# A folded block evicted once in fp32 and projected on two 64-row halves of TensorE, in place of fp16 high and low parts

**Profile.** How to read it: one execution, slowest core, us unless ns; L and a number is a source line. 1 busy time by engine, 2 the same in 40 slices (tenths; PEclk the granted TensorE clock), 3 DMA queues, 4 the chain that set the end, 5 groups by cost and what they waited for, 6 DMA issues and landing times.

```text
span 678.4 us, 18707 instructions
## 1 busy us (share of the span) xinstructions
PE 501.2 (74%) x7303; PEld 381.5 (56%) x7303; DVE 488.6 (72%) x943; ACT 389.6 (57%) x969; POOL 428.0 (63%) x466
## 2 busy tenths in 40 slices
PE   0461076869797978888689969895979598988765
PEld 0341064638484847675566647583848385746444
DVE  3846459797969795888687858886878859877700
ACT  1026255666666765684667657674667666847512
POOL 5878877777777777777767777577757773000000
PEclk9986577798989897998798979797988979978988
DMA  5711011212122211212121212121212121000000
GB/s 133 284 33 20 17 34 28 44 38 44 37 41 40 45 37 38 46 37 44 33 49 27 52 27 54 21 54 29 45 30 46 36 40 24 16 7 16 7 19 2
DMA packets 34054, 28.47 MB, mean 42 GB/s; under 512 B 13466, under 2 KB 26675, under 8 KB 33459
## 3 DMA queue, kind: packets, MB, share of 16 engines
q0 software_dynamic: 13312, 13.66, 11.4%
q1 hardware_dynamic: 20660, 13.55, 7.0%
HBM read 21.88 MB, written 0.01 MB: 32 GB/s over the span
## 4 chain that ended last, share of the span: by engine, by line
POOL 24%; issue 19%; DVE 19%; PE 14%; SPq 12%; ACT 8%; DMA 4%; DVEq 0%; ACTq 0%; POOLq 0%
POOL emb L343 23%; SPq L300 12%; DVE folded L836 4%; DMA pairs<-gram_s 3%; PE bank L504 3%; PE bank L402 2%; DVE var L844 2%; DVE gram_s L809 2%; PE bank L484 2%; ACT folded L614 2%; ACT square L634 2%; DVE emb_n L828 2%; DVE var L818 2%; DVE rstd L860 1%; PE bank L467 1%
## 5 line engine op out<-in xcount | busy, mean ns | idle before, releaser
L343 POOL DMA_INDIRECT emb<-in_table,rows_id x416 | 418.4, 1006 | 122.6 <-issue 120.8
L844 DVE TENSOR_REDUCE var<-square 128x16 f32<-128x512 f32 x128 | 86.2, 673 | 57.1 <-ACT square L634 55.7
L836 DVE TENSOR_TENSOR folded<-bank,folded 64x512 f16<-64x512 f32 x128 | 88.3, 690 | 41.0 <-ACT folded L614 32.7
L577 ACT ACTIVATE std<-var,eps 128x16 f32<-128x16 f32 (+1 forms) x160 | 48.2, 302 | 97.9 <-DVE var L844 81.7
L634 ACT ACTIVATE square<-bank 128x512 f32<-128x512 f32 x128 | 75.7, 592 | 43.0 <-PE bank L453 35.9
L467 PEld LDWEIGHTS bank<-tt 128*32 128x32 f32 x4096 | 50.5, 118 | 86.1 <-issue 76.8
L467 PE MATMUL bank<-tt 128*32 128x34 f32 x4096 | 65.2, 208 | 44.8 <-issue 31.2
L436 PEld LDWEIGHTS bank<-fold_w,emb_n 128*128 128x128 f32 x512 | 85.6, 201 | 17.4 <-DVE emb_n L828 8.2
L862 DVE TENSOR_TENSOR tt<-bank,rstd 128x512 f32<-128x512 f32 x128 | 88.5, 692 | 4.4
L436 PE MATMUL bank<-fold_w,emb_n 128*128 128x192 f32 (+4 forms) x512 | 87.0, 315 | 5.0 <-DVE emb_n L828 4.7
L614 ACT ACTIVATE folded<-bank 64x512 f16<-64x512 f32 x128 | 76.1, 595 | 17.7 <-PE bank L436 16.7
(11 more groups left out here) (131 smaller groups left out, 926.4 us busy)
## 6 DMA issues: line engine op xcount, KB each, us to landing
emb<-in_table,rows_id POOLq DMA_INDIRECT x416
pairs<-gram_s SPq DMA_DIRECT2D x256, 20.0 KB
dense_in<-in_dense_t SPq DMA_DIRECT2D x16, 128.0 KB, 3.3
tt<-in_dense_t SPq DMA_DIRECT2D x1, 2048.0 KB, 16.8
wl_sb<-in_wl SPq DMA_DIRECT2D x1, 1280.0 KB, 7.9
w_sb<-in_w SPq DMA_DIRECT2D x1, 1280.0 KB, 9.9
w_sb<-in_w SPq DMA_DIRECT2D x1, 512.0 KB, 11.7
ids_all<-in_ids SPq DMA_DIRECT2D x1, 208.0 KB, 2.4
```

The lines of the kernel that those rows point to most:

```text
L343: pool.indirect_dma_start(emb[n][:, k, h, :], None, table[:, :], bass.IndirectOffsetOnAxis(ap=rows_id[n][:, 2 * k + h:2 * k + h + 1], axis=0),
L836: low = dve.tensor_tensor(folded[D:P, h, m, :], fold_bank[h * D:(h + 1) * D, :], folded[0:D, h, m, :], ALU.subtract)
L844: dve.tensor_reduce(var2[s % 2][:], square[s % 2][:], AX.X, ALU.add).then_inc(var_done, 1)
```

**Timings so far.**

| what | value |
|---|---|
| time, median of 3 (lowest, highest) | 680.5 us (672.27, 681.1) |
| profiled execution, span | 678.4 us (its only time) |
| mean granted TensorE clock | 0.882 |
| busy: TensorE, VectorE, ScalarE, GpSimd | 501.2, 488.6, 389.6, 428.0 us |
| gathers by GpSimd, 416 | 418.4 us busy, 1006 ns each |
| fold evictions on ScalarE, 128 of 64x512 | 76.1 us, 595 ns each |
| fp16 copies `folded_b<-folded` on ScalarE, 64 of 64x1024 | 66.7 us, 1043 ns each |
| squares on ScalarE, 128 of 128x512 | 75.7 us, 592 ns each |

**Computes.**

```python
# 2048 samples, 26 embedding rows of 64 each, and 256 dense features
x = layer_norm(dense_t @ Wd.T, gd, bd)                   # one row of 128 per sample
y = layer_norm(einsum('bnd,ed->bne', e, Ws), gs, bs)     # 26 rows of 64 -> 26 rows of 128
y = einsum('bne,pn->bep', y, Wsi)                        # 26 rows -> 32 projected rows
y = swapaxes(layer_norm(y, gsi, bsi), 1, 2)
T = concatenate([x[:, None, :], y], axis=1)              # 33 rows of 128
Z = einsum('bnd,bmd->bnm', T, T)                         # gram matrix, strict lower triangle kept
out = layer_norm(Zflat @ Wl.T, gl, bl)                   # 512 wide, the first 384 kept
h = relu(concatenate([out, dense_t], 1) @ W_top1 + b_top1)
h = relu(h @ W_top2 + b_top2)
result = h @ W_top3
```

**Change tried.** ScalarE evicts a fold bank once, all 128 partitions, in fp32. Each half of the partitions is then the operand of one fp32 matmul on 64 rows of the array, with the weight on the same rows (it is there twice). The bias comes from a separate fp16 matmul on the same 64 rows, mostly zeros, with three rows filled. One call now projects both blocks of a pair, in even slots, and waits until both banks are free. The copies to `folded_b` and VectorE's subtraction are gone.

```diff
-        folded = sb("folded", [P, 2, NF, BS * PR], F16)
-        folded_b = sb("folded_b", [D + 3, 2, NF, BS * PR], F16)
+        folded = sb("folded", [P, NF, BS * PR])
+        bias_e, bias_q = sb("bias_e", [P, E], F16), sb("bias_q", [P, BS * PR], F16)
...
                 for h in range(2):
-                    sp.dma_start(folded_b[D + row:D + row + 1, h, :, :],
-                                 wsum_parts[:, v, :].unsqueeze(1).broadcast_to([1, NF, BS * PR])).then_inc(s_bias, 16)
+                    at = h * D + row
+                    sp.dma_start(bias_e[at:at + 1, :], bs_parts[:, u, :]).then_inc(s_bias, 16)
+                    sp.dma_start(bias_q[at:at + 1, :], wsum_parts[:, v, :]).then_inc(s_bias, 16)
...
-            def project(i, s):
-                m, h = divmod(s, 2)
+            def project(i, m):
                 pe.wait_ge(fold_out, count(i, 1, NF, m + 1))
-                pe.wait_ge(fold_again, count(i, 1, NF, m + 1))
-                await_(pe, norm_done, count(i, 1, BLOCKS, s - 1))
-                y = y_bank[s % 2][:]
-                pe.matmul(y, wg_hi[:], folded[:, h, m, :], start=True, stop=False)
-                pe.matmul(y, wg_lo[:], folded_b[:, h, m, :], start=False, stop=True).then_inc(y_done, 1)
+                await_(pe, norm_done, count(i, 1, BLOCKS, 2 * m))
+                halves = [slice(h * D, (h + 1) * D) for h in range(2)]
+                for h, rows in enumerate(halves):
+                    pe.matmul(y_bank[h][:], wg_sb[rows, :], folded[rows, m, :], start=True, stop=False)
+                for h, rows in enumerate(halves):
+                    pe.matmul(y_bank[h][:], bias_e[rows, :], bias_q[rows, :], start=False,
+                              stop=True).then_inc(y_done, 1)
...
-                    if c:
-                        project(i, s)
+                    if c and s % 2 == 0:
+                        project(i, s // 2)
...
             def fold_up(i, m):
                 act.wait_ge(fold_done, count(i, 1 if m else 0, NF, m + 1))
-                for h in range(2):
-                    high = act.activation(folded[0:D, h, m, :], fold_bank[h * D:(h + 1) * D, :], ACT.Copy)
-                high.then_inc(fold_high, 1)
-            def fold_repeat(i, m):
-                act.wait_ge(fold_high, count(i, 1 if m else 0, NF, m + 1))
-                act.activation(folded_b[0:D, :, m, :], folded[0:D, :, m, :], ACT.Copy).then_inc(fold_again, 1)
+                act.activation(folded[:, m, :], fold_bank[:], ACT.Copy).then_inc(fold_out, 1)
...
-            def fold_rest(i, m):
-                dve.wait_ge(fold_high, count(i, 1 if m else 0, NF, m + 1))
-                for h in range(2):
-                    low = dve.tensor_tensor(folded[D:P, h, m, :], fold_bank[h * D:(h + 1) * D, :],
-                                            folded[0:D, h, m, :], ALU.subtract)
-                low.then_inc(fold_out, 1)
```

More of the change, by code:

```diff
@@ L133, in build_tower @@
         gram_w = sb("gram_w", [P, P])
-        wg_hi = sb("wg_hi", [P, E], F16)
-        wg_lo = sb("wg_lo", [D + 3, E], F16)
+        bias_e, bias_q = sb("bias_e", [P, E], F16), sb("bias_q", [P, BS * PR], F16)
         bs_row = sb("bs_row", [1, E])
@@ L224, in build_tower @@
         fold_done, fold_out = sem("fold_done"), sem("fold_out")
-        fold_high, fold_again = sem("fold_high"), sem("fold_again")
         y_done, sq_done, var_done, std_done, rstd_done, norm_done, gram_done = (
@@ L275, in _ @@
             for row, (u, v) in enumerate([(0, 0), (0, 1), (1, 0)]):
-                sp.dma_start(wg_lo[D + row:D + row + 1, :], bs_parts[:, u, :]).then_inc(s_bias, 16)
                 for h in range(2):
-                    sp.dma_start(folded_b[D + row:D + row + 1, h, :, :],
-                                 wsum_parts[:, v, :].unsqueeze(1).broadcast_to([1, NF, BS * PR])).then_inc(s_bias, 16)
+                    at = h * D + row
+                    sp.dma_start(bias_e[at:at + 1, :], bs_parts[:, u, :]).then_inc(s_bias, 16)
+                    sp.dma_start(bias_q[at:at + 1, :], wsum_parts[:, v, :]).then_inc(s_bias, 16)
             def held(value):
@@ L382, in _ @@
             pe.wait_ge(s_fold_ready, 1)
-            pe.wait_ge(s_bias, 144)
+            pe.wait_ge(s_bias, 192)
             pe.wait_ge(s_wd_ready, 1)
@@ L665, in step @@
                         sqrt(std3[:], var3[:], 1.0 / O, z_std, eps_z)
-                    if a and s == 7:
-                        fold_repeat(i, 0)
                     if c:
@@ L680, in step @@
                             x_root(i)
-                    if c and s in FOLD_SLOT:
-                        fold_repeat(i, FOLD_SLOT.index(s) + 1)
                     if a and s == VAR_SLOT[0]:
@@ L738, in _ @@
             dve.memset(ones[:], 1.0)
+            dve.memset(bias_e[:], 0.0)
+            dve.memset(bias_q[:], 0.0)
             dve.memset(tt[0][:, :, PR + 1:TC], 1.0)
@@ L760, in _ @@
             dve.tensor_copy(bs_parts[:, 0, :], bs_row[:])
-            dve.tensor_copy(wg_hi[:], wg_sb[:])
             link(dve.tensor_copy(wsum_parts[:, 0, :], wsum))
             dve.tensor_tensor(bs_parts[:, 1, :], bs_row[:], bs_parts[:, 0, :], ALU.subtract)
-            dve.tensor_tensor(wg_lo[0:D, :], wg_sb[0:D, :], wg_hi[0:D, :], ALU.subtract)
             dve.tensor_tensor(wsum_parts[:, 1, :], wsum, wsum_parts[:, 0, :], ALU.subtract).then_inc(s_parts, 1)
@@ L844, in step @@
                         dve.tensor_reduce(var2[s % 2][:], square[s % 2][:], AX.X, ALU.add).then_inc(var_done, 1)
-                    if c and s in FOLD_SLOT:
-                        fold_rest(i, FOLD_SLOT.index(s) + 1)
                     if a and s == VAR_SLOT[0]:
@@ L891, in step @@
                         gram_pick(i, 1, (4, 6).index(s))
-                    if a and s == 6:
-                        fold_rest(i, 0)
                     if (a, c)[VAR_LAG] and s == VAR_SLOT[1] and VAR_END:
```

**Estimate beforehand.** TensorE was taken to bound the middle of the kernel. About 4 us more per tile over 15 tiles is 60 us, less about 35 us given back, for a forecast of 705 us, range 660 to 760.

**After the run.** Change in run time: +5.3%.

The changed kernel took 712.41 us (median of 4, 711.24 to 714.62) against 680.8 us before on the same chip: ratio 1.0526, interval 1.0473 to 1.0579. It is slower by about 5%. The profiled execution took 711.91 us, its span is 710.1 us, and the mean granted TensorE clock is 0.889.

A forecast was written before the change was run, and what follows sets the result against it.

The forecast's parts named there:

- The wait: Behind the third pair: normalizing needs about 7.5 us, TensorE has some 4 us of work, so about 3 us waiting per tile.
- breaking even: The pairs other than the third: 7 us or more of TensorE work behind the projection, so about no loss.
- The halves run side by side: Projection on TensorE: the two row halves were assumed to overlap, as matmuls on four column strips did.
- the 0.98 us for fp32: Projection on TensorE: 512 fp32 columns take about 0.98 us, from eight transposes in 1.97 us; fp16 about 0.22 us.
- The old cost of a pair: Projection before the change: 4 x 0.22 = 0.9 us per pair, against 1.2 us after it.
- 35 us for vanished waits and shorter folding: Whole kernel: shorter folding and vanished waits for operands give back about 35 us of the 60 us lost.
- The prediction's own sum: Per tile: about 3 us of waiting plus 1.2 us of fp32 work, less what is given back.
- The prediction's strongest way to a faster kernel: VectorE, relieved of 5.5 us per tile, frees the pairs in time: 655 us; faster by over 2% had chance 0.19.
- The other rival, halves that do not overlap: Projection on TensorE: the row halves run one after the other, kernel near 755 us; no chance of its own given.

**Why the prediction was right.**

**The main cause.** The changed kernel is 5% slower (712.4 us against 680.8 us) because it fills the two banks of projected blocks together and only when both are free, which takes away the block of slack between TensorE and VectorE. The same pairing put into the kernel before, with no matmul added, made it 804.4 us where that kernel took 675.3 us. Taking the pairing out of the changed kernel made it faster, 700.3 us (1.039 times the kernel before on its own chip, against 1.053 times), although the two halves then ran one after the other and TensorE had 5.1 us more work per tile. With the low parts left out, single blocks took 652.2 us and pairs 700.0 us.

**The wait was named rightly.** The prediction said that TensorE would wait about 3 us per tile behind the third pair, where it has little work left and VectorE still has two blocks to normalize. The trace shows this wait in every tile, 2.9 to 3.6 us, 3.3 us on average. It also shows a smaller one that the prediction had counted as breaking even: behind the fourth pair, 1.4 to 1.6 us. It is missing where the loop over two tiles turns: there TensorE stands still for 3.3 us or more in any case, in the kernel before as well. Waits for a bank came to 34.1 us in 280 us, 4.4 us per tile of 36.0 us, where the kernel before had 0.6 us.

**A term was missing: the clock.** After the wait behind the third pair the projection ran at the lower clock level and took 2.08 us instead of 1.13 us; counted to the next matmul, 2.44 us instead of 1.28 us. Not all of this is a loss against the kernel before, which has waits and slow matmuls of its own. The stretch from 180 to 460 us, before and after (the first number behind the engines is the granted clock):

```profile
180.00:460.00 280.00, 233.25 (x3595) 180.16 (x3593) 222.78 (x436) 185.11 (x478) 209.50 (x235) 0.91 0.20 40
180.00:460.00 280.00, 235.43 (x3432) 167.33 (x3433) 170.02 (x352) 128.05 (x392) 195.67 (x221) 0.91 0.18 37
```

The granted clock is 0.91 in both, and the lower level holds for 51 us in both. But TensorE is busy for 37.5 us of these before and for 46.5 us after. If half of that busy time is the price of half the clock, it is 2.3 us per tile before and 3.0 us after, 0.7 us more (an estimate from these numbers).

**The halves run side by side, as assumed, but the 0.98 us for fp32 was right by luck.** Two fp32 matmuls on two halves took 0.96 us to the next start; with single blocks the one of one half took 0.96 us as well. The Trainium skill, page "TensorE: Matmul & The Clock Gate", section "Packing small matmuls — row/col tiling", says that matmuls on different row groups of the array run concurrently; this trace agrees, with both halves in the 0.96 us of one. The prediction took the 0.98 us from eight transposes in 1.97 us. Those ran at the lower clock level, as the granted clock of that stretch shows; at the full clock eight like them took 1.09 us (first the two stretches, of clock 0.50 and 1.00):

```profile
329.30:331.20 1.90, 1.90 (x11) 1.80 (x10) 0.00 (x0) 0.60 (x1) 1.29 (x3) 0.50 0.13 26
221.20:222.20 1.00, 1.00 (x9) 0.99 (x10) 0.96 (x4) 1.00 (x4) 0.70 (x2) 1.00 0.20 29
...
221.20 1.09 PE L402 MATMUL bank<-identity,emb 128*128 128x128 f32 x8 [1.95 <-DMA emb<-in_table,rows_id]
```

From transposes at the full clock 512 columns would have been about 0.5 us, half of what an fp32 matmul takes here. The old cost of a pair was set a little too low: 0.88 us, where the timeline before has two matmuls and the step to the next in 0.52 us, 1.04 us per pair. The fp32 work adds 0.24 us per pair, 1 us per tile.

**What was given back was sized too low, and the close number is partly luck.** The prediction subtracted 35 us for vanished waits and shorter folding, 2.3 us per tile. In the kernel before, TensorE waited 5.1 us per tile for other things than a bank: 2.2 us at the turn of the loop, 2.8 us mostly for operands, pair data and gathers. In the changed kernel 1.3 us and 0.1 us of these are left, so 3.7 us are given back. The sum per tile is then 3.8 us more of waiting for a bank, 1 us of work and 0.7 us of clock, less 3.7 us: 1.8 us, as the periods say (36.0 - 34.2). The prediction's own sum was 3 + 1.2 - 2.3, about 1.8 us too. It fell short by 0.8 us in the wait and by 0.7 us in the clock, and by 1.4 us in what is given back, and these errors cancel.

**The other side.** The prediction's strongest way to a faster kernel was that VectorE, relieved of 5.5 us per tile, would run far enough ahead. It cannot: it can only work on blocks that TensorE has projected, and with both banks handed over at once it waits for the next pair. Its waits for squares grew from 55.7 to 168.2 us. The relief is real where blocks go singly: with one eviction and two fp16 matmuls per block, in the old order and without the low parts, the kernel took 652.2 us against 675.3 us. Under the pairing it mattered too: with the old evictions the paired kernel took 804.4 us, with the new ones and fp32 712.4 us (on another chip, where the kernel before took 680.8 us). The other rival, halves that do not overlap, is ruled out by the 0.96 us; its 755 us does not follow from its terms, as one more 0.98 us per pair on top of 705 us gives 764 us.

**What stays open.** Why TensorE stands still where the loop over two tiles turns. All six kernels have a pause of 3.3 to 3.9 us there, whatever releaser the profile names. Those with fp16 projections have a second one of 2.2 to 3.0 us in the middle of the same gram product; the two with fp32 projections do not, and this is most of what the change gave back at the loop. In the kernel before, the instruction queue's packets of 16 KB start 2.4 to 4.3 us apart around such a turn (320.96, 323.39, 326.48 and 330.81 us) and mostly 7 to 12 us apart elsewhere; so TensorE may be waiting for its program, but no run tests it. And whether the loss comes from waiting for the second bank or from the projection's earlier place in TensorE's program was not tried apart; both were changed together.

**What to carry to other kernels.**

Two buffers between two engines are worth a block of slack only while each is released and refilled by itself; whoever batches both to use the array better should first read how much work the producer has behind the batch, and whether the consumer is done by then. Busy time saved on an engine that waits for its input comes back as waiting, so look at what ends its idle time before counting the saving. A wait of several us on TensorE can be followed by slower matmuls, but the kernel before may pay for this too: compare the granted clock of the same stretch, and check at which clock a duration was read before scaling it. And hold the releaser that a profile names against the wait in the code; if that work had long been done, the wait is of another kind.

**What the runs showed of the hardware.**

Two fp32 matmuls of 512 columns on separate 64-row halves, into separate banks, cost no more together than one alone (0.96 us at the full clock). An fp32 transpose cost about half as much per column: eight of 128 columns took 1.09 us at the full clock, and 1.97 us at the lower level.

In the changed kernel, after 1.4 to 1.6 us of idling TensorE's next projection still ran at the full clock; after 2.9 to 3.6 us it ran at the lower level. That is not a rule: with the low parts left out and the pairs kept, one projection began at the full clock after 3.69 us of idling, and the clock fell 1.4 us later. First two lines of the changed kernel, then that one:

```profile
292.78 2.08 PE L444 MATMUL bank<-folded,wg_sb 64*128 64x512 f32 x4 [3.32 <-DVE tt L835]
303.70 1.13 PE L444 MATMUL bank<-folded,wg_sb 64*128 64x512 f32 x4 [1.63 <-DVE tt L835]
...
290.20 0.39 PE L445 MATMUL bank<-folded,wg_hi 64*128 64x512 f16 x2 [3.69 <-DVE tt L837]
```

Which level a projection got was not tested apart from what ran before the wait. A turn of the loop over two tiles cost TensorE 3.3 to 3.9 us in all six kernels, and in the four with fp16 projections 2.2 to 3.0 us more.
